# Two of every 104 gathered tiles by SyncE instead of one, with byte addresses made in advance

### Which function is being tuned?

```python
def _gine_conv(x, src, dst, e, W1, b1, W2, b2):
    msg = jax.nn.relu(x[src] + e)
    agg = jax.ops.segment_sum(msg, dst, num_segments=x.shape[0])
    h = x + agg
    h = jax.nn.relu(h @ W1 + b1)
    h = jax.nn.relu(h @ W2 + b2)
    return h
...
row, col = (edge_index[0], edge_index[1])
message = jnp.concatenate([x[row], x[col], edge_feat], axis=1)
message = _mlp(message, W_msg, b_msg, g_msg, beta_msg)
agg = jax.ops.segment_sum(message, col, num_segments=node_feat.shape[0])
return agg + node_feat
```

### What does the change do?

conv0 and conv1 give two tiles of each turn to SyncE: tile 25 of slab 3, in halves of 64 rows behind the loads of slabs 2 and 3, and tile 25 of slab 2, in halves behind those of slabs 0 and 1. The last pass keeps one, now tile 25 of slab 3. Sixteen numbers are loaded into registers at a time. The numbers are byte offsets: the preparation loads the node numbers of the two tiles of all turns, VectorE multiplies them by 384, and SyncE stores them to `hand_at` in DRAM, from where each turn takes 128 in one contiguous load. The table and the target are addressed as bytes. Two of the node tables have one row more, and two of the buffers two columns more, which nothing reads.

```diff
--- before.py
+++ after.py
@@ -19,6 +19,7 @@
 F32 = mybir.dt.float32
 BF16 = mybir.dt.bfloat16
 I32 = mybir.dt.int32
+U8 = mybir.dt.uint8
 ALU = mybir.AluOpType
 ACT = mybir.ActivationFunctionType
 AX_X = mybir.AxisListType.X
@@ -57,9 +58,11 @@
 
 
 GROUPS = [(c, c) for c in range(NC_)]
-BATCH = 8
-HAND = [(V - 1, 15, ((1, 0, 48), (2, 48, 88), (3, 88, 128)))]
-HAND_OF = {"conv0": 1, "conv1": 1, "last": 1}
+BATCH = 16
+HAND = [(V - 1, T - 1, ((2, 0, 64), (3, 64, P))), (V - 2, T - 1, ((0, 0, 64), (1, 64, P)))]
+HAND_OF = {"conv0": 2, "conv1": 2, "last": 1}
+ROW_BYTES = {"conv0": 384, "conv1": 384, "last": 384}
+SPARE = 2
 
 
 def hand_rows(tiles, j):
@@ -249,8 +252,10 @@
         lift = sb("lift", [C, C + 2])
         slab_sum = sb("slab_sum", [C, S])
 
-        h1_rows = nc.dram_tensor("h1_rows", (NPAD, C), F32, kind="Internal").ap()
-        p_rows = nc.dram_tensor("p_rows", (NPAD, C), F32, kind="Internal").ap()
+        h1_all = nc.dram_tensor("h1_rows", (NPAD + 1, C), F32, kind="Internal").ap()
+        p_all = nc.dram_tensor("p_rows", (NPAD + 1, C), F32, kind="Internal").ap()
+        h1_rows, p_rows = h1_all[0:NPAD, :], p_all[0:NPAD, :]
+        hand_at = nc.dram_tensor("hand_at", (len(HAND), ITERS * P), I32, kind="Internal").ap()
         q_rows = nc.dram_tensor("q_rows", (NPAD, C), F32, kind="Internal").ap()
         w_parts = nc.dram_tensor("w_parts", (4, EPAD), BF16, kind="Internal").ap()
         ea_parts = nc.dram_tensor("ea_parts", (3 * D + 1, EPAD), BF16, kind="Internal").ap()
@@ -262,6 +267,7 @@
         early_got = [sb(f"early_got{j}", [P, T * C]) for j in range(EARLY)]
         next_pass = {p: {f"idx{j}": nc.alloc_semaphore(f"{p}_idx{j}") for j in range(V)} for p in ("last", "conv1")}
         early = {n: nc.alloc_semaphore(f"early_{n}") for j in range(EARLY) for n in (f"got{j}{g}" for g in range(len(GROUPS)))}
+        early["handin"] = nc.alloc_semaphore("early_handin")
         early |= {n: nc.alloc_semaphore(f"early_{n}") for n in ("const", "cols", "nearout", *(f"idx{j}" for j in range(V)))}
         consts = [(ident, a["ident"]), (node_row, a["node_row"]), (first, a["first"]), (is_node, a["is_node"]),
                   (w_e0, a["w_e0"]),
@@ -318,6 +324,7 @@
                 self.due = sb("due", [1, S], F32, where)
                 self.ahead = sb("ahead", [1, S], F32, where)
                 self.near_b = sb("near_b", [S, T * P], BF16, where)
+                self.hand_n = [sb(f"hand_n{h}", [ITERS, P], I32, where) for h in range(len(HAND))]
 
             def gathers(self, gp, s):
                 for j in range(EARLY):
@@ -340,6 +347,16 @@
                 near_b = self.near_b
                 sp.wait_ge(s["set_near"], 32)
                 sp.dma_start(near, near_b[:]).then_inc(early["nearout"], 16)
+
+            def load_hand_nodes(self, sp):
+                for n, (slab, t, _) in zip(self.hand_n, HAND):
+                    src = a["src_t"].rearrange("(k v) p t -> k v p t", v=V)[:, slab, :, t:t + 1]
+                    sp.dma_start(n[:].rearrange("k (p i) -> k p i", i=1), src, allow_slow_non_contiguous=True).then_inc(early["handin"], 16)
+
+            def hand_places(self, v, sem):
+                v.wait_ge(early["handin"], 16 * len(HAND))
+                for n in self.hand_n:
+                    v.tensor_scalar(n[:], n[:], float(4 * C), None, ALU.mult).then_inc(sem, 1)
 
             def load_ones(self, act, s):
                 act.dma_start(w_parts[3:4, :], a["is_edge"]).then_inc(s["set_ones"], 16)
@@ -431,6 +448,9 @@
             HC = C + R if last else C
             M = C1 if last else C
             HANDS = HAND_OF[name]
+            wide_table = p_all if last else h1_all if stats else table
+            bytes_of = wide_table.rearrange("n c -> (n c)").bitcast(U8)
+            ROW_B = ROW_BYTES[name]
             with ExitStack() as st:
                 if split_edges:
                     w_f = sb(f"{name}_w_f", [P, COLS], F32, st)
@@ -447,7 +467,7 @@
                     with ExitStack() as place:
                         prep = Preparation(place)
                 idx = early_idx
-                got = early_got + [sb(f"{name}_got{j}", [P, T * C], F32, st) for j in range(EARLY, V)]
+                got = early_got + [sb(f"{name}_got{j}", [P, T * C + SPARE], F32, st) for j in range(EARLY, V)]
                 AT = 64 if stats else 0
                 row = [sb(f"{name}_row{r}", [AT + K, T * P], BF16, st) for r in range(U)]
                 hid = [sb(f"{name}_hid{i}", [P, CH * P], F32, st) for i in range(2)]
@@ -549,10 +569,15 @@
                     load_slab_idx(sp, idx[j], slab, s[f"idx{j}"])
 
                 def load_hand(sp, h, k):
-                    slab, t, _ = HAND[h]
-                    sp.dma_start(hand_i[h][:].rearrange("o (p i) -> o p i", i=1),
-                                 a["src_t"][bass.ds(k * V + slab, 1), :, t:t + 1],
-                                 allow_slow_non_contiguous=True).then_inc(s[f"hand_idx{h}"], 16)
+                    sp.dma_start(hand_i[h][:], hand_at[h:h + 1, bass.ds(k * P, P)]).then_inc(s[f"hand_idx{h}"], 16)
+
+                def store_hand_places(sp):
+                    sp.wait_ge(s["hand_made"], len(HAND))
+                    for h, n in enumerate(prep.hand_n):
+                        sp.dma_start(hand_at[h:h + 1, :].rearrange("o (k p) -> (o k) p", p=P), n[:]).then_inc(s["hand_kept"], 16)
+                    for x in (h1_all, p_all):
+                        sp.dma_start(x[NPAD:NPAD + 1, :], ones[0:1, 0:C]).then_inc(s["hand_kept"], 16)
+                    sp.wait_ge(s["hand_kept"], 16 * (len(HAND) + 2))
 
                 def fetch_rows(sp, k, j, final):
 
@@ -562,12 +587,15 @@
                         if not opening(k):
                             sp.wait_ge(s["add"], Q * (k - 1) + NC_ * slab + t // CH + 1)
                         sp.nop(nofuse=True)
+                        to = got[slab][:].bitcast(U8)
                         for at in range(lo, hi, BATCH):
-                            _, nodes = nc.values_load_multi_w_load_instructions(
-                                hand_i[h][0:1, at:at + BATCH], engines=(mybir.EngineType.SP,), min_val=0, max_val=NPAD - 1,
+                            end = min(at + BATCH, hi)
+                            _, places = nc.values_load_multi_w_load_instructions(
+                                hand_i[h][0:1, at:end], engines=(mybir.EngineType.SP,), min_val=0, max_val=4 * C * (NPAD - 1),
                                 skip_runtime_bounds_check_because="src names rows of the table, and the padding its last one")
-                            for p, node in zip(range(at, at + BATCH), nodes):
-                                sp.dma_start(got[slab][p:p + 1, t * C:(t + 1) * C], table[bass.ds(node, 1), :]).then_inc(s[f"hand{h}"], 16)
+                            for p, place in zip(range(at, end), places):
+                                sp.dma_start(to[p:p + 1, 4 * t * C:4 * t * C + ROW_B],
+                                             bytes_of[bass.ds(place, ROW_B)].unsqueeze(0)).then_inc(s[f"hand{h}"], 16)
                         if hi == P and not final:
                             load_hand(sp, h, k + 1)
 
@@ -739,6 +767,7 @@
                         go(v.tensor_copy(iota, node_row[:]))
                         done()
                         v.wait_ge(s["cols"], 16)
+                        prep.hand_places(v, s["hand_made"])
                     v.drain().then_inc(s["init"], 1)
                     v.sem_inc(s["step"], 1)
                     v.sem_inc(s["n_out"], 1)
@@ -1232,8 +1261,8 @@
                     if not split_edges:
                         for j in range(V - LEAD, V):
                             load_idx(sp, j, j)
-                    for h in range(HANDS):
-                        load_hand(sp, h, 0)
+                        for h in range(HANDS):
+                            load_hand(sp, h, 0)
 
                     def body(k, late, final=False):
                         if split_edges:
@@ -1245,6 +1274,10 @@
                                 load_features(sp, (k - START) * PAIRS + j // U)
                             next_idx(k, j, final)
                             slab_rows(k, j)
+                            if split_edges and opening(k) and j == 0:
+                                store_hand_places(sp)
+                                for h in range(HANDS):
+                                    load_hand(sp, h, 0)
                             fetch_rows(sp, k, j, final)
                         if split_edges:
                             store_parts(sp, k)
@@ -1637,6 +1670,7 @@
                         prep.store_near(sp, s)
                         for to, src in consts:
                             sp.dma_start(to[:], src).then_inc(s["const"], 16)
+                        prep.load_hand_nodes(sp)
                         sp.wait_ge(s["nearout"], 16)
                         sp.wait_ge(s["set_fits"], 1)
                         sp.nop(nofuse=True)
```

### What does the profiler show before the change?

How to read it: one execution, slowest core, us unless ns; L and a number is a source line. 1 busy time by engine, 2 the same in 40 slices (tenths; PEclk the granted TensorE clock), 3 DMA queues, 4 the chain that set the end, 5 groups by cost and what they waited for, 6 DMA issues and landing times. The chain is left out here.

```text
span 12096.9 us, 203118 instructions
## 1 busy us (share of the span) xinstructions
PE 9505.0 (79%) x34164; PEld 6791.2 (56%) x34164; DVE 7490.7 (62%) x15604; ACT 4881.0 (40%) x11020; POOL 9068.0 (75%) x9632
## 2 busy tenths in 40 slices
PE   6877777777777888899999989977777777777777
PEld 4555555555555555566666666655555555555555
DVE  5544444444444555566666666667777777777777
ACT  3333333333333334444444444444444444444444
POOL 7777777777777777777777777767777777777776
PEclk9999999999999655555555555555555555555555
DMA  3222222222222222222222222222222222222222
GB/s 99 47 48 48 48 50 48 49 49 48 50 48 48 67 52 51 52 57 55 57 56 56 57 56 57 55 52 53 52 53 54 53 54 53 53 54 53 54 53 56
DMA packets 615602, 652.08 MB, mean 54 GB/s; under 512 B 446920, under 2 KB 447401, under 8 KB 613946
## 3 DMA queue, kind: packets, MB, share of 16 engines
q0 software_dynamic: 306528, 471.44, 18.8%
q1 hardware_dynamic: 256342, 144.36, 5.1%
q10 hardware_dynamic: 51712, 27.54, 0.8%
HBM read 604.73 MB, written 39.43 MB: 53 GB/s over the span
## 5 line engine op out<-in xcount | busy, mean ns | idle before, releaser
L1350 PE MATMUL ps_pre<-w_e,conv_hid 97*128 97x96 f32 x12896 | 3266.4, 433 | 1141.1 <-DVE conv_part L639 1125.4
L1350 PEld LDWEIGHTS ps_pre<-w_e,conv_hid 97*128 97x128 f32 x12896 | 2873.3, 326 | 1885.2 <-issue 1282.9
L1350 PE MATMUL ps_pre<-last_w_q,last_hid 128*128 128x96 f32 x6448 | 1628.4, 432 | 1104.2 <-issue 488.4
L1350 PEld LDWEIGHTS ps_pre<-last_w_q,last_hid 128*128 128x128 f32 x6448 | 1439.9, 327 | 1490.1 <-issue 756.9
L621 ACT ACTIVATE conv_part<-ps_pre 128x384 bf16<-128x384 f32 x1736 | 815.8, 470 | 3505.0 <-DVE ps_pre L680 3502.3
L279 POOL DMA_INDIRECT early_got<-p_rows,early_idx x1612 | 1522.6, 945 | 515.5 <-issue 451.4
L279 POOL DMA_INDIRECT early_got<-h_rows,early_idx x1612 | 1522.7, 945 | 511.5 <-issue 476.8
L645 PE MATMUL ps_win<-conv_part,conv_hot 128*112 128x288 bf16 x6448 | 1904.0, 445 | 1.5 <-DVE conv_part L639 1.3
L279 POOL DMA_INDIRECT early_got<-in_x_rows,early_idx x1612 | 1525.0, 946 | 495.5 <-issue 447.6
L279 POOL DMA_INDIRECT last_got<-p_rows,early_idx x1581 | 1493.6, 945 | 482.0 <-issue 418.2
L279 POOL DMA_INDIRECT conv_got<-h_rows,early_idx x1581 | 1491.8, 944 | 481.9 <-issue 436.2
(11 more groups left out here) (255 smaller groups left out, 10743.3 us busy)
## 6 DMA issues: line engine op xcount, KB each, us to landing
conv_got<-in_x_rows SPq DMA_DIRECT2D x3968, 0.4 KB
conv_got<-h_rows SPq DMA_DIRECT2D x3968, 0.4 KB
last_got<-p_rows SPq DMA_DIRECT2D x3968, 0.4 KB
conv_row<-ea_parts SPq DMA_DIRECT2D x372, 84.5 KB
last_row<-ea_parts SPq DMA_DIRECT2D x372, 84.5 KB
early_got<-in_x_rows,early_idx POOLq DMA_INDIRECT x1612
early_got<-h_rows,early_idx POOLq DMA_INDIRECT x1612, 2.5
early_got<-p_rows,early_idx POOLq DMA_INDIRECT x1612, 2.5
```

The source lines that it names most:

```text
L1350: mm = pe.matmul(ps["pre"][q % 2][:, t * C:(t + 1) * C], hid[q % 2][0:P if last else C1, t * P:(t + 1) * P], w_q[j % U][:, c * C:(c + 1) * ...
```

### How fast was the old version?

| | |
|---|---|
| time, median of 3 (lowest, highest) | 12103.43 us (12101.94, 12105.52) |
| profiled execution, its own time; its span | 12098.88 us; 12096.9 us |
| busy share PE, PEld, DVE, ACT, POOL | 79%, 56%, 62%, 40%, 75% |
| queue of GpSimd's gathers (q0) | 306528 packets, 471.44 MB, 18.8% of 16 engines |
| queue of the other DMAs (q1) | 256342 packets, 144.36 MB, 5.1% |
| SyncE's row DMAs | 3968 in each pass, 0.4 KB each |
| indirect gathers of a pass by GpSimd | 3193, mean 943 to 946 ns |

### Faster or slower?

The edit hardly moved the run time (+0.49%).

The changed kernel takes 12159.57 us (median of 8 runs, 12155.3 to 12163.67); the kernel before, on the same chip, 12100.84 us. The ratio is 1.0049, 95% interval 1.0038 to 1.0060: 59 us slower, where some 60 us faster was forecast. The profiled execution has a span of 12160.9 us, 64 us more than before. The share of busy time barely shows it: POOL 74% instead of 75%.

A forecast was written before the change was run, and what follows sets the result against it. GpSimd's gathers were taken to bound conv0 and conv1, with SyncE's ability to keep up deciding the outcome. The sum was 12103 - 77 (62 gathers fewer) + 15 (word loads in the preparation) = 12041 us, range 12015 to 12200.

The forecast's parts named there:

- GpSimd bounds the steady turns: In conv0 and conv1 GpSimd starts 801 or 802 gathers in 1000 us, while TensorE has 237 and 92 us to spare.
- a gather less is worth 1.25 us of each: Each turn of conv0 and conv1 loses one GpSimd gather of 1.247 us, if SyncE keeps up.
- conv1 has room for one per cent: In conv1 TensorE, busy 908 us of 1000, was said to leave room for the one per cent gain.
- SyncE can bring 256 rows in a turn: SyncE's rows in conv0 and conv1 turns: 102 us needed of 112 us available, 10 us to spare.
- 0.40 us a row: SyncE's cost per row: 0.06 to 0.07 us of register load plus about 0.33 us for the remainder.
- The register arithmetic is gone: In SyncE's row work, ready byte addresses were expected to remove the arithmetic (37 ns shown per row) and its gap.
- the last pass stays: The last pass keeps the same 103 gathers a turn, so its time should not change.
- the start costs 15 us: In the preparation, two loads of 3968 separate words ahead of the first slab were estimated to add 15 us.
- asked for more than a slab before they are needed: SyncE's row requests were said to come over a slab ahead of need; no time was added for this.
- SyncE's allowance: Per turn after the change: 127.1 us less 15 us other work, leaving 112 us for 256 rows, 0.44 us each.
- the forecast's 77 us: The predicted gain in conv0 and conv1: 62 turns x 1.247 us less, before adding 15 us of preparation.
- The strongest way to the other side: SyncE's arithmetic stays, sixteen-loads cost double: 0.5 us a row, about 12950 us; 0.46 gives 12220. Slower overall: 0.24.

### Why was the prediction wrong?

The main cause: the change makes the start of conv0 130 us longer, and that outweighs the 66 us that its shorter turns give in the two passes (39 us in conv0 by the count of gathers, 27 us measured in conv1). What makes the start longer is SyncE's work: two loads of single words hold it up for some 50 us, and then 256 rows a turn, ahead of the edge rows and the next indices, make its opening turns 121 us long where TensorE needed 103. GpSimd waits 143 us in the first 1000 us, 16 us before the change.

**That GpSimd bounds the steady turns, and that a gather less is worth 1.25 us of each: right.** GpSimd starts 801 or 802 gathers in 1000 us before and after. With the start mended, conv1 took 37 us less with the second tile than without it, 1.20 us a turn; against the kernel before it was 30 us, since the one-tile kernel was itself 7 us slower there. In the changed kernel conv1 shows 27 of 39 us. 9 of the missing 12 are two waits of GpSimd for TensorE, 6.8 and 2.0 us, in the second turn of conv1; the kernel before has none above 0.3 us there. That conv1 has room for one per cent holds for its steady turns, not for its beginning.

**That SyncE can bring 256 rows in a turn: right, and nearly to the number.** 0.40 us a row was forecast; with its register loads a row takes 0.41 us, of which the load is 0.077 us (0.06 to 0.07 was estimated). A turn of SyncE takes 121 us, where 102 for the rows and 15 for the rest, 117 us, were forecast. The register arithmetic is gone, and a load of sixteen registers takes 1.23 us, 1.6 times one of eight. SyncE had 44 us of 1000 to spare in conv0.

**That the last pass stays: right,** 2 us from first gather to last.

**That the start costs 15 us: wrong, and this is the step that failed.** The term for the two loads of single words was 15 us, an estimate with no row behind it; they cost some 50 us. The rest of the start stood at nothing: the rows were said to be asked for more than a slab before they are needed, and what stands behind them in SyncE's order was not counted. The whole of the start cost 130 us: 51 us with one tile given to SyncE, 79 us more with the second. Three things were in it.

- The word loads. The second of the two, 7936 separate words in all, took 27.7 us to issue and held the next DMA for 22.6 us, and VectorE waited 49.6 us for them ahead of the start of the pass, which came 54 us late (156.7 against 102.6 us; 5 us of that come from an earlier load). With the same numbers loaded in whole rows the start was 46 us earlier and the kernel 41 us faster, at 12119 us. The trace of before already had a hint: four loads of a column of 96 words took 1.63 to 7.15 us each to issue there. The Trainium skill, in "DMA: Bandwidth & Descriptors", section "Rules for kernel authors", says that a last dimension with a stride comes out as one descriptor per element and should be made contiguous; these traces agree: with whole rows the queue carried 7874 packets fewer, one per row in place of one per word, and the issue took 0.94 us instead of 28.
- The opening turns are not the steady ones. GpSimd does not bound them: it has gathered nearly a whole turn before TensorE begins, and TensorE runs after it at 103 us a turn, until at turn 3, the fourth, the kernel binds the two (GpSimd may then be only a few chunks ahead). The forecast took the steady turn of 128 us as SyncE's allowance everywhere. SyncE's new 121 us a turn is within it, and yet is the bound in the opening turns, some 18 us a turn above TensorE's pace: from 200 to 400 us TensorE waited 31.5 us for edge rows that SyncE asks for behind its gathered rows, and not at all before the change. Letting GpSimd run free until turn 12 gave 41 us back, by itself.
- The order of SyncE's work. Its row DMAs stand ahead of the index loads of the next turn, and GpSimd waited 85 us for those. Alone this cost nothing: with the two index loads moved forward the kernel stayed at 12165 us, because GpSimd then waited elsewhere. It counts once the wait for TensorE is gone: with GpSimd free until turn 12 the 85 us stayed, and the start then cost 84 us.

With all three mended (whole rows loaded, the indices of slabs 0 and 1 first, GpSimd free until turn 12) the kernel took 12062.5 us, 38 us faster than before (ratio 0.9969). Of the forecast's 77 us, some 32 were lost there to one wait for the indices of slab 2, which were still asked for behind the rows, and 9 in conv1, both by the size of the waits. No run moves the indices of slab 2 as well. So the forecast gain is there in the steady turns, and in the changed kernel the start took it and 59 us more.

The strongest way to the other side was said to be a SyncE that can't keep up in every turn, at 12220 to 12950 us. The time ended on that side, but not that way: SyncE keeps up in the steady turns. So it is luck that 12160 us lies within the range, which went to 12200 us. The two times of that way are also too low by its own figures: 0.5 us a row gives 143 us a turn, 14.6 us more than 128.4, and 62 turns some 13010 us; 0.46 us gives 132.8 us a turn and some 12375 us.

How far each of the three parts goes in the 130 us is not settled to the microsecond, since they hide one another: 41 us for the whole rows alone, 41 us for GpSimd's freedom alone, nothing for the indices alone, 97 us for all three.

### What carries over to other kernels?

When work is moved onto an engine that has time to spare on average, look at its first turns by themselves: there another engine sets the pace, the allowance is smaller, and everything that stands behind the new work in program order starts later. Price a new preparation by a row of the trace that has the same access pattern; two DMAs of 3968 single words each cost some 50 us together here, and held up what was queued behind them. When one wait is taken away and nothing happens, look where it came back before it is called harmless: two waits one behind the other have to be taken away together.

### What did the runs show of the hardware?

- A load of registers from SBUF by SyncE takes 0.78 us for eight and 1.23 us for sixteen, so the larger load is cheaper per row, 77 against 98 ns. A row DMA takes 225 to 228 ns to issue in either form, whether the rows are named in floats or in bytes.
- Editing conv0 and conv1 changed the last pass. In two kernels that differ from others here only in giving SyncE one tile instead of two in conv0 and conv1, VectorE stood 5.3 us once a turn (mean from 10000 to 11000 us) at one instruction of the last pass with nothing to wait for; in the kernels with two tiles it was 2.0 to 2.2 us at the same instruction, and before the change 3.3 us. GpSimd fell from 801 to about 790 gathers in 1000 us, 41 or 42 us over the pass; from 8300 to 11990 us it waited 62 and 68 us for TensorE's `ps_pre` ahead of slabs 0 and 1, 29 us in the changed kernel. The last pass's source was the same; what differs is what stands ahead of it, and with it the place of its instructions. The Trainium skill, in "Runtime: NRT & Kernel Launch", section "Instruction fetch mechanics", says that a taken branch to a place outside the pages at hand makes the engine wait for a fetch. A stand once a turn would agree with it; no run here shows the fetch itself, so the cause is argued, not shown.
